# Pool's subtractions of 832 columns written as two instructions of 416

## The chip, the cores and the metric

The kernel runs on one core of a Trainium2 chip. The metric is the device time of one execution in microseconds (us). A core has a matrix engine (TensorE, PE in the profile; PEld is its loading of weights), VectorE (DVE), ScalarE (ACT), GpSimd (POOL, here called Pool) and a queue that issues DMAs (SyncE, SP). Each engine works through its own list of instructions in order and waits on semaphores for the others.

## The reference

A graph attention network of two layers, then a transformer block whose second half is a mixture of experts. All of it is float32.

```python
x = x + gat2(elu(gat1(layernorm(x))))     # 1250 nodes, 768 wide; layer 1 has 4 heads of 512
y = layernorm(x)
y = y + attention(layernorm(y, ln1))      # 12 heads of 64
y = y + moe(layernorm(y, ln2))            # 8 experts of 384, the best 2 of each token
out = x + y

# a graph layer:   alpha = softmax over the edges into a node of leaky_relu(s[src] + d[dst])
#                  out[dst] = sum of alpha * h[src]
# attention:       softmax(q k^T / 8) v, per head
```

## The kernel before

TensorE multiplies float16 here. To keep float32's accuracy, each matrix is held as two float16 halves: the high half is the value rounded, the low half is what the rounding left over (value - high). A product then takes three matmuls, high by high, high by low and low by high (`pair_product`, L74 to L76). So wherever values are made on the chip, somebody has to subtract the high half from the float32 value. The change concerns two places where Pool does that.

**Aggregation of the graph layers** (`EdgeWeights`, used by `aggregate_heads` for layer 1 and by `aggregate_nodes` for layer 2). The edges are held as dense tables of counts, so a layer is a softmax over all nodes. A unit is one head and one block of destination nodes (418, 416 or 416 of them in layer 1, 256 or 226 in layer 2); a step is a pair of source tiles of 128 nodes, so five steps make a unit. In a step ScalarE adds (L945), VectorE takes the larger of two sums (L952), ScalarE takes the exponent (L959), VectorE multiplies by the counts (L965), ScalarE writes the high half (L977), and Pool subtracts it, for both tiles at once, in `pool_lo` (L982). TensorE waits for the low half (`lo_ready`), and ScalarE may reuse a step's float32 slot six steps later, when it is there.

**Attention** (`attend`). The 12 heads go in 6 pairs. Pair i makes its probabilities in 30 slots (3 blocks of queries by 10 tiles of keys, both heads at once): TensorE makes the scores, ScalarE the exponents (L1812) and the high half (L1821), Pool or VectorE the low half (`split_weights`, L1697), TensorE multiplies by the values (L1987, L1992). `pools(n)` says which engine makes the low half of slot n: Pool in three of four slots in the middle of a pair, in one of three at its ends, in every second slot of the last pair; 110 slots of 180 are Pool's. Float32 values and halves lie in rings of four slots (`RING`), so ScalarE waits for the low half of slot n - 4.

In the same slots the next pair is prepared by "jobs": TensorE makes q, k and v, and, so that the exponents stay small, a first pass of scores whose maxima VectorE takes (L1867, out of PSUM). TensorE has two banks for jobs and waits for VectorE before it writes a bank again. VectorE also makes, in its one list in order: the low half of the weights of the pair after next (L1837, in three slots of a pair), copies of k and q (L1855), the finished heads, with a reciprocal (L1725), a product (L1728) and a low half (L1735), and, at the end of a pair, the maxima in the form in which TensorE uses them, the stack (L1880, L1884, two instructions each).

Of the kernel before, what the change touches and what calls it, by code (L numbers as in the profile page):

```python
# [20 lines left out]
ALU = mybir.AluOpType  # L21
# [30 lines left out]
def rows(t):  # L52

    return P if t < NT - 1 else LAST
# [835 lines left out]
class EdgeWeights:  # L890
# [88 lines left out]
    def pool_lo(self, pool, n):  # L979
        u, k, j, at, w, work = self.place(n)  # L980
        pool.wait_ge(self.hi_ready, n + 1)
        pool.tensor_tensor(self.lo[:, u % 2, k:k + 2, 0:w], work, self.hi[:, u % 2, k:k + 2, 0:w], ALU.subtract  # L982
                           ).then_inc(self.lo_ready, 1)

    ACT_STEPS, DVE_STEPS = 3, 2

# [605 lines left out]
def attend(nc, s, xt, w_qkv, w32, w_loaded, out_hi, out_lo):  # L1592
# [36 lines left out]
    RING = 4  # L1629
    with ExitStack() as scope:  # L1630
# [11 lines left out]
        work = sb("work", [P, RING, 2, 512], F32)  # L1642
        p_hi = sb("p_hi", [P, RING, 2, 512], F16)
        p_lo = sb("p_lo", [P, RING, 2, 512], F16)
# [13 lines left out]
        hi_ready = sem("hi_ready")  # L1658
        lo_ready = [sem(f"lo_ready{i}") for i in range(2)]
# [11 lines left out]
        def slot(n):  # L1671
            i, r = divmod(n, SLOTS)
            b, k = divmod(r, NT)
            return i, b, k, BLOCKS[b][0], BLOCKS[b][1], rows(k)

        def pools(n):

            i, r = divmod(n, SLOTS)
            if i == PAIRS - 1:
                return n % 2 == 1  # L1680
            return r % 4 != 0 if QK_JOBS <= r < QK_JOBS + MAX_SLOTS else r % 3 == 2
# [12 lines left out]
        def split_weights(eng, n):  # L1694
            i, b, k, at, w, r = slot(n)
            eng.wait_ge(hi_ready, n + 1)
            eng.tensor_tensor(p_lo[0:r, n % RING, :, 0:w], work[0:r, n % RING, :, 0:w], p_hi[0:r, n % RING, :, 0:w],  # L1697
                              ALU.subtract).then_inc(lo_ready[pools(n)], 1)
# [39 lines left out]
        @block.sync  # L1738
        def _(sp):
            for n in range(3 * PAIRS):  # L1740
                i, m = divmod(n, 3)
                if n < 2:

                    continue

                sp.wait_ge(w_lo_ready, n - 1)
                load_qkv(sp, w32, w_qkv, i, m, w_loaded[n % 2])

        @block.gpsimd
        def _(pool):  # L1750
            pool.memset(stack[:, :, :], 0.0).then_inc(zeroed, 1)
            pool.memset(maxima[:, :, :], 0.0).then_inc(zeroed, 1)
            pool.wait_ge(zeroed, 2)
            pool.wait_ge(stacks_zeroed, 2)
            for hd, b in ((0, 64), (1, 0)):
                pool.memset(k2[b:b + 1, :, hd, :], 1.0)
                ins = pool.memset(k2[b + 32:b + 33, :, hd, :], 1.0)
            ins.then_inc(constants_ready, 1)
            for n in range(PAIRS * SLOTS):
                if pools(n):  # L1760
                    split_weights(pool, n)

        @block.scalar
        def _(act):
# [972 lines left out]
```

## Time and profile before

| | |
|---|---|
| time, median of 3 runs | 2291.31 us (2290.48 to 2294.48) |
| the profiled execution | 2289.79 us, of which the profile's span is 2288.0 |
| PE busy | 1827.7 us, 80% |
| DVE busy | 1397.1 us, 61% |
| ACT busy | 987.9 us, 43% |
| POOL busy | 582.2 us, 25% |
| granted clock of PE, mean | 0.894 of full speed |

The profile shows one execution. Busy time is that of instructions, from start to end, so an instruction that stands still in the middle counts as busy. In a row of a timeline the first number is the start, the second the length, and a bracket at the end says how long the engine stood idle before it and whom it waited for. An idle engine costs nothing unless someone waits for what it has yet to do. Layer 1's aggregation lies from 454 to 760 us, layer 2's from 1016 to 1113, attention's slots from 1258 to 1851.

### The profile page before, as it was taken

The page shows a single profiled execution, that of the slowest core. Times are in us where ns is not written, and L with a number is a line of the kernel's source. Part 1 is how long each engine was busy: PE and PEld are TensorE (multiplying, and loading weights), DVE is VectorE, ACT ScalarE, POOL GpSimd, SP SyncE. Part 2 cuts the span into 40 slices and gives each one's busy share as a digit, 9 for nine tenths or more (in the row PEclk, how much of TensorE's full clock was granted, in tenths as well). Part 3 has the DMA queues.
Part 4 walks back from the last instruction along what each step waited for, and adds up shares of the span by engine and source line. Part 5 has one row for each costly group of instructions (what it writes and reads, how often), then busy time and mean ns, then how long its engine had stood idle before and what let it go on. Part 6 is the DMA issues. An engine that isn't in the chain of part 4 may idle for free. (4 is left out here: it accounts for less than half of the span.)

```text
span 2288.0 us, 31829 instructions
## 1 busy us (share of the span) xinstructions
PE 1827.7 (80%) x11858; PEld 998.6 (44%) x11859; DVE 1397.1 (61%) x2638; ACT 987.9 (43%) x1685; POOL 582.2 (25%) x479
## 2 busy tenths in 40 slices
PE   5757996289999699859867989898999976329992
PEld 2323443145555356535533545454545434315661
DVE  8996554787777431159546677677767644636324
ACT  0003214287777320056420666656666841425430
POOL 6970000053333100004010233332324410530004
PEclk9998996589999899959977999999999988559996
DMA  6002100001110252012000000000000011168436
GB/s 259 1 29 74 47 1 0 21 5 34 36 33 31 86 174 70 1 61 63 28 27 13 17 15 15 8 15 8 8 1 1 1 42 38 60 233 288 171 111 223
DMA packets 75096, 134.28 MB, mean 59 GB/s; under 512 B 10582, under 2 KB 42838, under 8 KB 74944
## 3 DMA queue, kind: packets, MB, share of 16 engines
q1 hardware_dynamic: 68960, 105.84, 13.6%
q0 software_dynamic: 5984, 26.39, 3.5%
q8 instruction: 98, 1.61, 0.3%
q14 instruction: 54, 0.44, 0.1%
HBM read 85.37 MB, written 46.83 MB: 58 GB/s over the span
## 5 line engine op out<-in xcount | busy, mean ns | idle before, releaser
L1697 POOL TENSOR_TENSOR a_p_lo<-a_work,a_p_hi 128x832 f16<-128x832 f32 (+3 forms) x110 | 196.4, 1789 | 474.7 <-ACT a_p_hi L1821 474.7
L982 POOL TENSOR_TENSOR x<-g_work,g_p_hi 128x832 f16<-128x832 f32 (+1 forms) x60 | 111.8, 1864 | 477.6 <-ACT g_p_hi L977 477.6
L1867 DVE TENSOR_REDUCE a_maxima<-bank 128x1 f32<-128x418 f32 x360 | 197.8, 586 | 31.7 <-PE bank L1952 27.4
L1812 ACT ACTIVATE a_work<-bank 128x416 f32<-128x416 f32 (+2 forms) x360 | 165.8, 513 | 54.5 <-PE bank L1974 53.5
L1821 ACT ACTIVATE a_p_hi<-a_work 128x832 f16<-128x832 f32 (+2 forms) x180 | 161.6, 898 | 5.2
L74 PE MATMUL bank<-g_p_hi,h_hi 128*128 128x416 f16 (+1 forms) x480 | 163.6, 341 | 0.0
L76 PE MATMUL bank<-g_p_hi,h_lo 128*128 128x416 f16 (+1 forms) x480 | 163.1, 340 | 0.0
L75 PE MATMUL bank<-x,h_hi 128*128 128x416 f16 (+1 forms) x480 | 163.0, 340 | 0.0
L1952 PE MATMUL bank<-a_k,a_q 128*128 128x418 f16 x360 | 120.2, 363 | 47.2 <-DVE a_maxima L1867 32.9
L381 POOL TENSOR_SCALAR e_one_src<-e_iota,e_table 125x128 f16<-125x128 f16 x192 | 136.6, 730 | 18.4 <-DVE e_table L445 18.4
L570 PE MATMUL bank<-e_one_key,e_one_src 125*128 125x240 f16 x640 | 102.0, 270 | 38.0 <-DVE e_one_src L469 29.3
L1973 PE MATMUL bank<-a_q,a_k 128*128 128x416 f16 (+2 forms) x360 | 125.1, 347 | 7.8 <-DVE a_q L1872 7.8
L1974 PE MATMUL bank<-a_q,a_k 128*128 128x416 f16 (+2 forms) x360 | 124.1, 345 | 0.0
L74 PE MATMUL bank<-p_w_hi,p_x_hi 128*128 128x384 f16 (+1 forms) x320 | 105.1, 328 | 21.8 <-DMA p_x_lo<-hidden_lo 21.8
L75 PE MATMUL bank<-p_w_lo,p_x_hi 128*128 128x384 f16 (+1 forms) x320 | 105.1, 328 | 0.0
L76 PE MATMUL bank<-p_w_hi,p_x_lo 128*128 128x384 f16 (+1 forms) x320 | 105.0, 328 | 0.0
L466 DVE TENSOR_SCALAR e_one_key<-e_iota,e_table 125x480 f16<-125x480 f16 x320 | 104.7, 366 | 0.1
L232 ACT ACT_TABLE_LOAD x2 | 2.6, 1283 | 230.6 <-PEq L301 164.5
L1697 DVE TENSOR_TENSOR a_p_lo<-a_work,a_p_hi 128x832 f16<-128x832 f32 (+1 forms) x70 | 71.7, 1024 | 43.2 <-ACT a_p_hi L1821 42.3
L74 PE MATMUL bank<-x,xt_hi 128*128 128x512 f16 x240 | 91.5, 381 | 7.8 <-DVE x L668 7.8
L775 DVE CUSTOM_DVE_ANT_0 m_shifted<-m_mask,x 128x1280 f32<-128x1280 bf16 (+1 forms) x50 | 74.6, 1492 | 34.3 <-ACT m_mask L870 21.7
L1952 PEld LDWEIGHTS bank<-a_k,a_q 128*128 128x128 f16 x360 | 35.9, 101 | 133.3 <-DVE a_maxima L1867 94.2
(341 smaller groups left out, 4792.0 us busy)
## 6 DMA issues: line engine op xcount, KB each, us to landing
x_w<-in_L_ffn_W SPq DMA_DIRECT2D x48, 384.0 KB, 4.1
slot_rows<-e_zeros SPq DMA_DIRECT2D x1, 10368.0 KB, 37.0
x_row<-slot_rows SPq DMA_DIRECT2D x27, 384.0 KB, 3.4
slot_out<-x_y SPq DMA_DIRECT2D x27, 384.0 KB, 2.4
x<-in_x SPq DMA_DIRECT2D x2, 3456.0 KB
qkv_w<-in_L_ffn_Wqkv SPq DMA_DIRECT2D x18, 384.0 KB, 3.5
w<-in_L_gnn_W SPq DMA_DIRECT2D x4, 1536.0 KB, 6.8
w<-in_L_gnn_W SPq DMA_DIRECT2D x16, 384.0 KB, 5.5
```

The costliest lines, as they stand in the source:

```text
L74: pe.matmul(out, lhs_hi, rhs_hi, start=first, stop=False)
L75: pe.matmul(out, lhs_hi, rhs_lo, start=False, stop=False)
L76: return pe.matmul(out, lhs_lo, rhs_hi, start=False, stop=last)
L381: pool.tensor_scalar(one_src[0:TILE_E, j, :], iota[0:TILE_E, 0:P], table[0:TILE_E, g, 1, j:j + 1], None, ALU.is_equal).then_inc(src_onehot ...
L982: pool.tensor_tensor(self.lo[:, u % 2, k:k + 2, 0:w], work, self.hi[:, u % 2, k:k + 2, 0:w], ALU.subtract).then_inc(self.lo_ready, 1)
L1697: eng.tensor_tensor(p_lo[0:r, n % RING, :, 0:w], work[0:r, n % RING, :, 0:w], p_hi[0:r, n % RING, :, 0:w], ALU.subtract).then_inc(lo_ready ...
L1812: ins = act.activation(work[0:r, n % RING, hd, 0:w], s.ps[2 * (n % 2) + hd][0:r, 0:w], ACT.Exp, scale=scale)
L1821: act.activation(p_hi[0:r, n % RING, :, 0:w], work[0:r, n % RING, :, 0:w], ACT.Copy).then_inc(hi_ready, 1)
L1867: ins = dve.tensor_reduce(maxima[0:rows(t), hd * NT + t, g:g + 1], bank[0:rows(t), 0:BLOCKS[g][1]], AX.X, ALU.max)
L1952: ins = pe.matmul(bank[0:rows(t), 0:w], q1[:, i % 2, hd, t * P:t * P + rows(t)], k1[:, i % 2, hd, at:at + w], start=True, stop=True)
L1973: pe.matmul(out, k1[:, i % 2, hd, keys], q1[:, i % 2, hd, at:at + w], start=True, stop=False)
L1974: ins = pe.matmul(out, k2[:, i % 2, hd, keys], q2[:, i % 2, hd, at:at + w], start=False, stop=True)
```

## The change

`pool_lo` gives Pool one instruction for each of the two source tiles, and attention one for each of the two heads of a slot, in place of one instruction for both. In layer 1 and in attention that makes two of 416 or 418 columns from one of 832 or 836, in layer 2 two of 256 or 226 from one of 512 or 452. Pool waits once before the two, as before, and tells the others once, after the second. Nothing else is moved, and VectorE's own share of the subtractions in attention stays one instruction (`split_weights`). Pool's list grows by 60 + 25 + 110 = 195 instructions.

```diff
--- before.py
+++ after.py
@@ -979,8 +979,10 @@
     def pool_lo(self, pool, n):
         u, k, j, at, w, work = self.place(n)
         pool.wait_ge(self.hi_ready, n + 1)
-        pool.tensor_tensor(self.lo[:, u % 2, k:k + 2, 0:w], work, self.hi[:, u % 2, k:k + 2, 0:w], ALU.subtract
-                           ).then_inc(self.lo_ready, 1)
+        for i in range(2):
+            ins = pool.tensor_tensor(self.lo[:, u % 2, k + i, 0:w], work[:, i, :], self.hi[:, u % 2, k + i, 0:w],
+                                     ALU.subtract)
+        ins.then_inc(self.lo_ready, 1)
 
     ACT_STEPS, DVE_STEPS = 3, 2
 
@@ -1758,7 +1760,12 @@
             ins.then_inc(constants_ready, 1)
             for n in range(PAIRS * SLOTS):
                 if pools(n):
-                    split_weights(pool, n)
+                    i, b, k, at, w, r = slot(n)
+                    pool.wait_ge(hi_ready, n + 1)
+                    for hd in range(2):
+                        ins = pool.tensor_tensor(p_lo[0:r, n % RING, hd, 0:w], work[0:r, n % RING, hd, 0:w],
+                                                 p_hi[0:r, n % RING, hd, 0:w], ALU.subtract)
+                    ins.then_inc(lo_ready[1], 1)
 
         @block.scalar
         def _(act):
```

`wait_lo` counts `lo_ready[1]` by slots, so a slot still raises it once.

## Rows read from the trace of the kernel before

**Rows 1.** The page, costliest groups: Pool's subtractions in attention and aggregation
```profile
L1697 POOL TENSOR_TENSOR a_p_lo<-a_work,a_p_hi 128x832 f16<-128x832 f32 (+3 forms) x110 | 196.4, 1789 | 474.7 <-ACT a_p_hi L1821 474.7
L982 POOL TENSOR_TENSOR x<-g_work,g_p_hi 128x832 f16<-128x832 f32 (+1 forms) x60 | 111.8, 1864 | 477.6 <-ACT g_p_hi L977 477.6
```

**Rows 2.** Busy time by stretch: stretch, its length, then PE, PEld, DVE, ACT, POOL, clock
```profile
455.00:760.00 305.00, 294.33 (x1590) 157.69 (x1591) 227.31 (x316) 230.14 (x369) 111.78 (x60) 0.97 0.09 29
1471.00:1578.10 107.10, 97.67 (x780) 51.60 (x778) 78.00 (x123) 67.91 (x119) 34.01 (x20) 1.00 0.04 12
```

**Rows 3.** Waits of TensorE in attention: total us, times, longest
```profile
PE bank L1952 <- DVE a_maxima L1867: 28.1, 27, 2.4
PE bank L1987 <- POOL a_p_lo L1697: 1.4, 1, 1.4
```

**Rows 4.** Timeline, one place of pair 3, and the last hole like it
```profile
1533.23 1.76 POOL L1697 TENSOR_TENSOR a_p_lo<-a_work,a_p_hi 128x832 f16<-128x832 f32 x1 [4.39 <-ACT a_p_hi L1821]
1533.27 2.54 DVE L1837 SCALAR_TENSOR_TENSOR a_w_lo<-qkv_w,a_w_hi 128x768 f16<-128x768 f32 x1
1536.37 0.35 PE L1952 MATMUL bank<-a_k,a_q 128*128 128x416 f16 x1 [1.59 <-DVE a_maxima L1867]
...
1643.55 0.35 PE L1952 MATMUL bank<-a_k,a_q 128*128 128x416 f16 x1 [1.59 <-DVE a_maxima L1867]
```

**Rows 5.** Timeline, another place of pair 3, and the last hole like it
```profile
1543.91 1.76 POOL L1697 TENSOR_TENSOR a_p_lo<-a_work,a_p_hi 128x832 f16<-128x832 f32 x1 [6.48 <-ACT a_p_hi L1821]
1544.43 1.69 DVE L1735 TENSOR_TENSOR heads_lo<-a_value,heads_hi 128x418 f16<-128x418 f32 x1
1546.68 0.35 PE L1952 MATMUL bank<-a_k,a_q 128*128 128x416 f16 x1 [0.74 <-DVE a_maxima L1867]
...
1760.82 0.35 PE L1952 MATMUL bank<-a_k,a_q 128*128 128x416 f16 x1 [0.74 <-DVE a_maxima L1867]
```

**Rows 6.** Timeline, the stack's write near the end of pair 3
```profile
1569.94 1.77 POOL L1697 TENSOR_TENSOR a_p_lo<-a_work,a_p_hi 128x832 f16<-128x832 f32 x1 [0.71 <-ACT a_p_hi L1821]
1570.55 1.20 DVE L1880 TENSOR_SCALAR a_stack<-a_greatest 128x10 f16<-128x10 f32 x1
1572.30 0.22 PE L1958 MATMUL bank<-ident,a_stack 128*128 128x128 f16 x1 [0.15 <-DVE a_stack L1884]
```

**Rows 7.** Two lines' instructions: count, min/median/max ns, first and last start
```profile
L1837 DVE SCALAR_TENSOR_TENSOR a_w_lo<-qkv_w,a_w_hi x18: 894/949/2548, 1162.2 to 1659.5; 128x768 f16<-128x768 f32 x18
L1735 DVE TENSOR_TENSOR heads_lo<-a_value,heads_hi x18: 585/1143/1969, 1327.1 to 1855.3; 128x416 f16<-128x416 f32 x12, 128x418 f16<-128x418 f32 x6
```

**Rows 8.** Timeline, Pool and VectorE in the norm before the experts
```profile
1940.65 2.50 POOL L2139 TENSOR_TENSOR arena<-x_w,arena 128x768 f16<-128x768 f32 x1 [91.05 <-ACT arena L2134]
1941.57 2.40 DVE L207 SCALAR_TENSOR_TENSOR arena<-x,n_moments,n_row_gain_bias 128x768 f32<-128x768 f32 x1
1943.11 4.66 POOL L2139 TENSOR_TENSOR arena<-x_w,arena 128x768 f16<-128x768 f32 x2
```

**Rows 9.** Pool's subtractions by shape: busy us, mean ns; and two in a row
```profile
L1697 POOL TENSOR_TENSOR a_p_lo<-a_work,a_p_hi 128x836 f16<-128x836 f32 x24 | 42.5, 1775 | 225.9 <-ACT a_p_hi L1821 225.9
L982 POOL TENSOR_TENSOR g_p_lo<-g_work,g_p_hi 128x452 f16<-128x452 f32 x5 | 5.1, 1043 | 9.4 <-ACT g_p_hi L977 9.4
...
1558.53 3.51 POOL L1697 TENSOR_TENSOR a_p_lo<-a_work,a_p_hi 128x832 f16<-128x832 f32 x2 [2.39 <-ACT a_p_hi L1821]
```

**Rows 10.** Timeline, where a stage of the graph layers waits for Pool
```profile
463.24 2.37 POOL L982 TENSOR_TENSOR x<-g_work,g_p_hi 128x836 f16<-128x836 f32 x1 [304.08 <-ACT g_p_hi L977]
...
1054.20 0.34 PE L74 MATMUL bank<-h_hi,g_p_hi 128*128 128x384 f16 x1 [0.17 <-POOL g_p_lo L982]
```

**Rows 11.** Timeline, a copy of k behind a Pool subtraction in pair 3
```profile
1500.97 1.78 POOL L1697 TENSOR_TENSOR a_p_lo<-a_work,a_p_hi 128x836 f16<-128x836 f32 x1 [13.42 <-ACT a_p_hi L1821]
1502.83 0.22 DVE L1855 COPY a_k<-a_k 64x256 f16<-64x256 f16 x1
1503.87 0.34 PE L1952 MATMUL bank<-a_k,a_q 128*128 128x418 f16 x1 [0.49 <-DVE a_k L1855]
```

## Prediction

> **What bounds the kernel now.** The page comes first: Pool is busy a quarter of the span, and its two groups of subtractions wait for ScalarE far longer than they work [rows 1]. So Pool is nowhere short of time, and a dearer Pool instruction costs only where somebody waits for its last bit. The busy time by stretch says where the change can act at all [rows 2]. In the first layer's aggregation TensorE works 294 of 305 us; in a middle pair of attention heads (1471 to 1578.1) it works 97.7 of 107.1, with no other engine near that. So in a pair some 9.4 us of TensorE's time are holes. The list of waits says whom TensorE waits for in attention: 28.1 us, the most of all, for VectorE's maxima, and once, 1.4 us, for a low half by Pool [rows 3]. The chain of work that ended last reaches back only into the experts, behind all that the change touches, so TensorE's holes are the measure here.
>
> Next: why VectorE is late with the maxima. The timelines of VectorE, Pool and TensorE side by side show it at two places of a pair. At 1533.27 VectorE starts the low half of the weights (L1837), 0.04 us after a Pool subtraction has started. It ends at 1535.81, 0.82 after Pool's end at 1534.99, and takes 2.54 us; TensorE then lacks a maximum for 1.59 [rows 4]. The same instruction has a median of 0.949 [rows 7]. At 1544.43 the low half of the finished heads (L1735) starts inside a Pool subtraction, ends 0.45 after it, takes 1.69 where its shortest takes 0.585, and TensorE waits 0.74 [rows 5, 7]. Two engines that touch no common data wait for one another: some VectorE instructions stand still until Pool's whole instruction is over. It happens with two operands in SBUF; the maxima, which read PSUM, never get longer. The stack write (L1880) is caught too: 1.20 us for ten columns [rows 6].
>
> This repeats. The 1.6 hole stands in pairs 1 to 4 (the fifth and sixth split no weights for a later pair), the last at 1643.55 [rows 4]; the 0.74 hole stands in pairs 1 to 5, the last at 1760.82 [rows 5], and the 0.15 hole behind the stack likewise [rows 6]: 4, 5 and 5 times.
>
> **The change, part by part.** It puts a seam in the middle of each Pool subtraction. Length of a half: 836 columns take 1775 ns and 452 take 1043 [rows 9], so (1775 - 1043) / 384 = 1.906 ns a column and 1043 - 452 x 1.906 = 182 ns besides; 416 columns: 974 ns. Bounds: above, the row of 452 (1043); below, in proportion to the columns, 1043 x 416/452 = 960. Two Pool instructions in a row take 3.51 us where each takes 1.765, so they overlap by 0.02 or so [rows 9]. A pair of halves is then 1.92 instead of 1.77: +0.15 (by the bounds +0.12 to +0.29).
>
> Does VectorE get in at the seam? The nearest rows are in the norm before the experts, where Pool has subtractions ready one behind another and VectorE wants to go on: Pool starts at 1940.65, VectorE's next starts at 1941.57 and ends at 1943.97, and Pool's next, started at 1943.11, takes part of a 4.66 us couple instead of 2 x 1.64 [rows 8] (1.64 is what 768 columns take by the line above). So VectorE passed between two Pool instructions, although the second was ready. I take it that it does so at the seam.
>
> *Weights' low half, 4 times.* It begins when the first half ends, 1.77 - 0.97 = 0.79 earlier. VectorE's later maxima come 0.79 earlier, and the hole shrinks from 1.59 to 0.80: -3.2 us. Nothing hides this: the extra in VectorE's instruction (2.54 - 0.95 = 1.59) and the hole are equal. Bounds: 0 (not let in) and -6.4 (VectorE comes first, as it misses doing by 0.04).
>
> *Heads' low half, 5 times.* Begun at 1544.43, it can go on at 1544.88 instead of 1545.67, so 0.79 earlier; the hole is only 0.74: -3.7 us. The longest of its kind (1969 ns in [rows 7], one in a pair) has no hole behind it and gives nothing.
>
> *Stack, 5 times.* Two short writes follow each other there. The first gets through at the seam, the second asks when Pool's second half has the way, and ends with it: 1571.71 + 0.15. So +0.12 each after the little that now lies between, +0.6 us. If both slip through, the hole of 0.15 goes: -0.75.
>
> *Tails of Pool's pairs.* Pool ends 0.15 later. In each pair a copy (L1855, 1502.83) starts 0.08 after Pool's end at 1502.75 and would now wait some 0.08; behind it TensorE has a hole of 0.49 that waits for that copy's sequel [rows 11]: 5 x 0.08 = +0.4 us (0 to +0.75).
>
> *Where a low half is awaited.* The first of the aggregation (Pool from 463.24, with all of TensorE's work of that stage behind it), the tenth step of the node aggregation (the last hole that waits for Pool there ends at 1054.20 [rows 10]), and the very last of attention [rows 3]: three times +0.15 = +0.45. In the node aggregation VectorE has two-operand work all the time, so there it wins at one half what it loses at the other; I keep -0.5 to +0.9 for it. Elsewhere a later low half costs nothing: in attention nobody but TensorE, that one time, is seen to wait for Pool, and in the aggregation TensorE's own work covers it. If that cover went, +0.15 at each of 110 pairs in attention would be +16 us.
>
> Sum: -3.2 - 3.7 + 0.6 + 0.4 + 0.45 = -5.4 us. Against the profiled execution (2288.0 of span, 2289.79 in all) that is 2284.4; its time lies 1.5 below the median, so for the median 2291.31 - 5.4 = 2285.9. The later stages start that much earlier and keep their lengths.
>
> **Rivals.** *Shut out at the seam.* The second half has nothing to wait for and begins a little before the first has ended, so VectorE may find the way held without a break. Then each of the 14 collisions lasts 0.15 longer (+2.1), with tails and ends +0.4 and +0.45: +2.95 us, 2294.3, slower than before. It decides if VectorE's weights' low half ends 0.82 after the end of the second half and not of the first. Against it stand the rows of the norm, where Pool's next was ready too.
>
> The Trainium skill, GPSIMD Engine Reference, section Instruction dispatch, says that consecutive Pool instructions are no barrier between Pool's cores, each of which starts its share of the next as soon as its own share is done. By that rule there need be no moment in which all of Pool has let go, and the time would be the 2294.3 of this rival; by the rows of the norm it is 2285.9. The trace speaks against the rule having this effect, though its couples there are separate subtractions with waits of their own.
>
> *Relief that doesn't arrive.* TensorE comes earlier and waits longer at the next hole (2.4 us for the maxima behind a reciprocal is the longest). Then the -6.9 falls away and the dearer parts stay: 2291.3 to 2292.8. Against it: VectorE stands before those later instructions waiting for TensorE or ScalarE, so they move along.
>
> *VectorE first.* If Pool starts 0.04 later or VectorE as much earlier, the weights' low half doesn't collide: 4 x 0.80 more, 2282.7. But the order of 0.04 is the same in all four pairs.
>
> **How the numbers follow.** The forecast has 0.68, with its own range from -3 (seam of less use, stack and tails dear) to -7.2 (stack freed, tails nothing): 2284.1 to 2288.3. Shut out 0.12, no arrival 0.13, VectorE first 0.05, anything else 0.02. The range 2282.0 to 2291.5 holds nearly all of the forecast, VectorE first, and most of no arrival: about 0.81. Faster or slower means by over 0.2%, 4.6 us, about what a measurement of this kernel can tell from no change. The forecast lies close to that bound: 0.49 of its 0.68 beyond it, with VectorE first 0.54. Slower by that much needs the shut-out with dearer halves: 0.06. The rest, 0.40, is within.
>
> **What would show it.** In the profile after: halves of 0.97 and pairs of about 1.92; L1837's longest near 1.75 instead of 2.55 and the hole behind it 0.8; L1735's at most 1.2 and no hole behind it; L1880 first short, then long; attention shorter by about 5.5 us and every other stage the same to 0.5. Wrong it would be if L1837 still takes 2.5 or more, if the holes move elsewhere in the pair with its length unchanged, or if ScalarE or TensorE are seen waiting for Pool inside a pair.

## The result, and the profile after

The kernel with halves takes 2279.32 us (median of 7 runs, 2276.87 to 2285.1), the kernel before, run beside it, 2292.34 (2290.48 to 2294.48): a ratio of 0.9949 [0.9936, 0.9962]. It is faster by 13.0 us (8.7 to 14.7 by the ratio's interval), where 5.4 were forecast, and lies below the forecast's range. The profiled execution took 2277.68 us, 2275.9 of it span, against 2289.79 and 2288.0 before.

The page's groups of Pool, which answer to [rows 1]: twice as many instructions, at 1011 and 1043 ns instead of 1789 and 1864.

```profile
L1766 POOL TENSOR_TENSOR a_p_lo<-a_work,a_p_hi 128x416 f16<-128x416 f32 (+3 forms) x220 | 216.9, 1011 | 445.2 <-ACT a_p_hi L1828 445.2
L983 POOL TENSOR_TENSOR x<-g_work,g_p_hi 128x416 f16<-128x416 f32 (+1 forms) x120 | 122.6, 1043 | 467.7 <-ACT g_p_hi L977 466.9
```

The timeline after (start, length, engine, and in brackets the idle time before it) at the three places of pair 3 that [rows 4 to 6] show of before, and at attention's end. L1844 is the low half of the weights, L1737 that of the heads, L1887 and L1891 are the stack, L1959 and L1965 are TensorE's matmuls behind them.

```profile
1531.85 0.97 POOL L1766 TENSOR_TENSOR a_p_lo<-a_work,a_p_hi 128x416 f16<-128x416 f32 x1 [4.25 <-ACT a_p_hi L1828]
1531.88 1.76 DVE L1844 SCALAR_TENSOR_TENSOR a_w_lo<-qkv_w,a_w_hi 128x768 f16<-128x768 f32 x1
1534.19 0.35 PE L1959 MATMUL bank<-a_k,a_q 128*128 128x416 f16 x1 [0.81 <-DVE a_maxima L1874]
...
1541.74 2.26 POOL L1766 TENSOR_TENSOR a_p_lo<-a_work,a_p_hi 128x416 f16<-128x416 f32 x2 [5.41 <-ACT a_p_hi L1828]
1542.25 0.91 DVE L1737 TENSOR_TENSOR heads_lo<-a_value,heads_hi 128x418 f16<-128x418 f32 x1
1543.72 0.35 PE L1959 MATMUL bank<-a_k,a_q 128*128 128x416 f16 x1
...
1566.97 0.98 POOL L1766 TENSOR_TENSOR a_p_lo<-a_work,a_p_hi 128x416 f16<-128x416 f32 x1 [0.56 <-ACT a_p_hi L1828]
1567.58 0.41 DVE L1887 TENSOR_SCALAR a_stack<-a_greatest 128x10 f16<-128x10 f32 x1
1567.88 0.18 DVE L1887 TENSOR_SCALAR a_stack<-a_greatest 128x10 f16<-128x10 f32 x1
1567.90 0.98 POOL L1766 TENSOR_TENSOR a_p_lo<-a_work,a_p_hi 128x416 f16<-128x416 f32 x1
1568.10 0.84 DVE L1891 SCALAR_TENSOR_TENSOR a_stack<-a_greatest,a_stack 128x10 f16<-128x10 f32 x1
1569.17 0.33 PE L1965 MATMUL bank<-ident,a_stack 128*128 128x128 f16 x3
...
1842.44 0.37 PE L1994 MATMUL bank<-a_p_hi,a_v_hi 98*64 98x416 f16 x2 [1.53 <-POOL a_p_lo L1766]
```

L1844 ends at 1533.64, 0.82 after the first half's end at 1532.82: VectorE got in at the seam. The hole behind it is 0.81 instead of 1.59. Behind L1737 and behind the stack a row without a bracket stands where holes of 0.74 and 0.15 were. At the end TensorE waits 1.53 for Pool instead of 1.40.

TensorE's waits in attention after (us in total, times, longest), beside [rows 3]:

```profile
PE bank L1959 <- DVE a_maxima L1874: 20.6, 18, 2.4
...
PE bank L1959 <- DVE a_k L1862: 2.5, 5, 0.5
...
PE bank L1994 <- POOL a_p_lo L1766: 1.5, 1, 1.5
```

The maxima cost 20.6 us instead of 28.1, in 18 holes instead of 27. That is 7.5 us; the time fell by 13.0. Most of the rest is in TensorE's own busy time. Busy time by stretch (stretch, length, PE, PEld, DVE, ACT, POOL, granted clock) before: all of attention, from the first exponent to the last product with values; pair 2; and four stretches of 3.4 us.

```profile
1260.60:1850.70 590.10, 544.48 (x4289) 282.08 (x4287) 409.43 (x635) 390.80 (x687) 196.41 (x110) 0.99 0.03 8
...
1362.30:1471.00 108.70, 99.33 (x780) 52.17 (x782) 78.04 (x123) 67.99 (x120) 34.14 (x20) 0.98 0.04 12
...
1347.80:1351.20 3.40, 3.40 (x16) 1.15 (x14) 2.27 (x4) 2.26 (x4) 0.74 (x1) 0.50 0.00 0
1457.00:1460.40 3.40, 3.40 (x16) 1.30 (x15) 2.31 (x4) 2.16 (x4) 1.57 (x1) 0.50 0.00 0
1672.10:1675.50 3.40, 3.40 (x16) 1.18 (x14) 2.54 (x4) 2.25 (x4) 0.35 (x1) 0.50 0.02 5
1777.90:1781.30 3.40, 3.40 (x15) 1.42 (x15) 2.87 (x5) 1.72 (x3) 0.00 (x0) 0.50 0.00 0
```

The same after: all of attention, pairs 2 and 3, and the two stretches of this kind that are left.

```profile
1264.30:1843.50 579.20, 541.17 (x4290) 281.28 (x4288) 399.66 (x635) 390.97 (x686) 216.93 (x220) 0.99 0.03 9
1362.90:1469.60 106.70, 99.05 (x780) 52.05 (x780) 75.92 (x123) 67.99 (x120) 37.90 (x39) 0.98 0.04 12
1469.60:1575.00 105.40, 97.70 (x780) 51.63 (x780) 75.72 (x123) 67.97 (x119) 37.90 (x39) 1.00 0.04 12
...
1454.30:1457.70 3.40, 2.92 (x11) 1.10 (x13) 3.07 (x6) 0.94 (x3) 0.00 (x0) 0.51 0.00 0
1771.80:1775.20 3.40, 3.40 (x16) 1.38 (x16) 2.23 (x4) 2.08 (x4) 1.65 (x2) 0.50 0.00 0
```

In the short stretches the granted clock is 0.50: TensorE runs at 1.2 GHz instead of 2.4. Each lies within some 1.5 us of the end of the hole of 2.4 us that the maxima leave behind a reciprocal in each of the first five pairs, and only there; but not every such hole has one. A stretch costs about 1.66 us: pair 2 before works 99.33 us at clock 0.98, pair 3 works 97.67 at 1.00 [rows 2]; the kernels below put it between 1.3 and 1.8. There were 4 and are 2. So attention is 10.90 us shorter, of which 7.59 is idle time (45.62 to 38.03, length less PE's busy time) and 3.31 is busy time, which is the two stretches. The span shrank by 12.1; the other 1.2 lie in stages that differ as much between two executions of one program (first experiment).

### The profile page after: what moved, and what is told of

Read it like the earlier page. It is cut to its first block and busy times, and to the rows that moved or that the text cites. A ratio compares the mean times of both kernels' runs of the same rounds, so it can differ in the third digit from the quotient of the medians.

```text
span 2275.9 us, 32024 instructions
## 1 busy us (share of the span) xinstructions
PE 1825.9 (80%) x11858; PEld 997.7 (44%) x11859; DVE 1386.7 (61%) x2638; ACT 989.0 (43%) x1685; POOL 616.8 (27%) x674
## 3 DMA queue, kind: packets, MB, share of 16 engines
q1 hardware_dynamic: 68960, 105.84, 13.7%
## 5 line engine op out<-in xcount | busy, mean ns | idle before, releaser
L1766 POOL TENSOR_TENSOR a_p_lo<-a_work,a_p_hi 128x416 f16<-128x416 f32 (+3 forms) x220 | 216.9, 1011 | 445.2 <-ACT a_p_hi L1828 445.2
L983 POOL TENSOR_TENSOR x<-g_work,g_p_hi 128x416 f16<-128x416 f32 (+1 forms) x120 | 122.6, 1043 | 467.7 <-ACT g_p_hi L977 466.9
L1959 PE MATMUL bank<-a_k,a_q 128*128 128x418 f16 x360 | 120.7, 364 | 39.5 <-DVE a_maxima L1874 23.2
L74 PE MATMUL bank<-x,xt_hi 128*128 128x512 f16 x240 | 91.7, 382 | 7.8 <-DVE x L668 7.8
L75 PE MATMUL bank<-x,xt_hi 128*128 128x512 f16 x240 | 91.6, 382 | 0.0
```

The lines of the kernel that those rows point to most:

```text
L74: pe.matmul(out, lhs_hi, rhs_hi, start=first, stop=False)
L75: pe.matmul(out, lhs_hi, rhs_lo, start=False, stop=False)
L983: ins = pool.tensor_tensor(self.lo[:, u % 2, k + i, 0:w], work[:, i, :], self.hi[:, u % 2, k + i, 0:w], ALU.subtract)
L1766: ins = pool.tensor_tensor(p_lo[0:r, n % RING, hd, 0:w], work[0:r, n % RING, hd, 0:w], p_hi[0:r, n % RING, hd, 0:w], ALU.subtract)
L1959: ins = pe.matmul(bank[0:rows(t), 0:w], q1[:, i % 2, hd, t * P:t * P + rows(t)], k1[:, i % 2, hd, at:at + w], start=True, stop=True)
```

## The experiments

Every profile was read in the same way: attention's length, PE's busy time in it, the difference (idle), and the number of stretches at clock 0.5 inside it. The ratio is to the kernel before, run beside the kernel on the same chip. (In the rows of e3, e4, e8 and e12 five or six matmul records of 4290 are missing, which makes about 1 us of busy time look idle.)

| kernel | median us | ratio [95%] | length | PE busy | idle | at 0.5 |
|---|---|---|---|---|---|---|
| before (profile) | 2292.34 | 1 | 590.10 | 544.48 | 45.62 | 4 |
| after (profile) | 2279.32 | 0.9949 [0.9936, 0.9962] | 579.20 | 541.17 | 38.03 | 2 |
| e1 before again | 2291.40 | 0.9999 [0.999, 1.0009] | 590.10 | 544.51 | 45.59 | 4 |
| e2 attention only | 2278.10 | 0.994 [0.9925, 0.9955] | 579.20 | 541.14 | 38.06 | 2 |
| e3 aggregation only | 2292.36 | 0.9998 [0.9988, 1.0008] | 590.00 | 543.47 | 46.53 | 4 |
| e4 after again | 2281.06 | 0.9953 [0.9939, 0.9968] | 577.70 | 538.61 | 39.09 | 1 |
| e5 meeting slots | 2277.07 | 0.9945 [0.9932, 0.9958] | 579.20 | 541.25 | 37.95 | 2 |
| e6 other slots | 2290.26 | 0.9998 [0.9988, 1.0008] | 590.30 | 544.56 | 45.74 | 4 |
| e7 reciprocal in two | 2306.22 | 1.0074 [1.0059, 1.0088] | 605.80 | 547.50 | 58.30 | 5 |
| e8 that, and halves | 2295.85 | 1.0028 [1.0019, 1.0037] | 597.20 | 547.50 | 49.70 | 6 |
| e9 short reciprocal | 2265.48 | 0.9901 [0.9887, 0.9915] | 568.40 | 538.70 | 29.70 | 0 |
| e10 that, and halves | 2256.90 | 0.9866 [0.9851, 0.9881] | 560.30 | 538.51 | 21.79 | 0 |
| e11 meeting slots in four | 2278.11 | 0.9958 [0.9946, 0.997] | 576.80 | 541.10 | 35.70 | 2 |
| e12 weights elsewhere | 2277.93 | 0.996 [0.9945, 0.9974] | 577.50 | 537.12 | 40.38 | 0 |
| e13 whole, 4 more matmuls | 2294.72 | 1.0007 [0.9998, 1.0017] | 593.90 | 548.32 | 45.58 | 4 |
| e14 whole, 8 more | 2297.37 | 1.0024 [1.0013, 1.0035] | 595.20 | 549.36 | 45.84 | 2 |
| e15 halves, 4 more | 2287.61 | 0.9978 [0.9966, 0.999] | 586.40 | 548.38 | 38.02 | 4 |
| e16 halves, 8 more | 2292.17 | 0.9995 [0.9984, 1.0006] | 587.70 | 549.59 | 38.11 | 2 |

### Which of the two places, and is it chance

`e1_before_again` takes both edits back, `e2_attention_only` that in `pool_lo`, `e3_aggregation_only` that in attention, `e4_after_again` is the kernel after. The edit of e2:

```diff
-        for i in range(2):
-            ins = pool.tensor_tensor(self.lo[:, u % 2, k + i, 0:w], work[:, i, :], self.hi[:, u % 2, k + i, 0:w],
-                                     ALU.subtract)
-        ins.then_inc(self.lo_ready, 1)
+        pool.tensor_tensor(self.lo[:, u % 2, k:k + 2, 0:w], work, self.hi[:, u % 2, k:k + 2, 0:w], ALU.subtract
+                           ).then_inc(self.lo_ready, 1)
```

> The kernel before once more, unchanged. Every theory: ratio 1.000, within 0.2%. What it is for is a second profile: if the half-clock stretches of 3.4 us inside the attention pairs (four in the first profile of before, two in that of the change) come by chance, their number differs from four here; if they belong to the kernel, there are four again.

> Only attention's subtractions are in two. Theory (VectorE gets in at the seam, TensorE's holes shrink): the holes behind the weights' low half 0.8 instead of 1.6, behind the heads' low half and the stack none, together -7.7 us in the pairs, +0.13 at attention's end, and a clock that dips less often, up to -3.4 more: -8 to -11 us, 2281 to 2284. Rival (a good part of the 12 us comes from the aggregation): -5 us or less, 2287 or more.

> Only the two aggregations' subtractions are in two. Theory: no hole of TensorE shrinks there, the first low half of each layer comes later: +0.3 to +2 us, within 0.2%. Rival (the aggregation brings a part of the 12 us): -3 to -6 us.

> The changed kernel once more, beside the others on one chip. Theory: the sum of the two halves, -7 to -11 us, with 2 to 5 dips of the clock in attention. Rival (chance of the first seven runs): -5 us, the forecast's own number.

All of the gain is attention's: e2 has it whole, e3 none. e1's attention is as long as before's, though its span was 2292.3 and not 2288.0: the other stages vary by 4 us from one execution to the next, so of a profile's span only attention's part is read here. e4 is the same program as after and had one stretch at 0.5 instead of two: how many there are isn't quite fixed by the program, and one is fewer than the two to five expected. e2 gained 13 us, more than the 8 to 11 expected.

### Which slots

`e5_meeting_slots` keeps the halves in 15 of Pool's 110 slots alone, those at the three places (14, 17 and 26 of the first five pairs); `e6_other_slots` in the other 95. Aggregation is whole in both, as in all that follow.

```diff
+                    if i == PAIRS - 1 or n % SLOTS not in (14, 17, 26):
+                        split_weights(pool, n)
+                        continue
...
```

> In attention only the slots at places 14, 17 and 26 of pairs 1 to 5 are subtracted in two: the 15 of Pool's 110 in which VectorE's weights' low half, heads' low half and stack meet Pool. Theory (the seam helps where the two engines meet, nowhere else): the whole gain of attention in two, 45.6 us of holes in the pairs down to 38, 0.994 of before. Rival (shorter Pool instructions help everywhere alike): 15/110 of it, -2 us, 0.999.

> All of attention's subtractions in two but those 15. Theory: the holes of before, 45.6 us, and its time, 1.000, at most 0.1 us more at attention's end. Rival: 95/110 of the gain, -11 us, 0.995.

TensorE's largest group of waits in attention, e5:

```profile
PE bank L1960 <- DVE a_maxima L1875: 20.6, 18, 2.4
```

and e6:

```profile
PE bank L1960 <- DVE a_maxima L1875: 27.5, 23, 2.4
```

Fifteen halved slots give what all of them give (579.20 us, 20.6 of waits), the 95 others nothing. So the gain comes from the collisions at the three places, and when these are relieved the stretches at 0.5 go from 4 to 2 as well; whether directly or by the shorter pairs, this doesn't tell.

### The long hole, and what follows it

If the stretches at 0.5 come with the hole of 2.4 us behind the reciprocal, they should change with it. `e7_reciprocal_in_two` leaves Pool's subtractions whole and writes the reciprocal as two, one slot apart; `e8_reciprocal_and_subtraction` has attention's halves too.

```diff
+        def invert_lead(dve, nb):
+            w = BLOCKS[nb % len(BLOCKS)][1]
+            dve.wait_ge(den_copied, nb + 1)
+            dve.reciprocal(inverse[:, 0:w // 2], inverse[:, 0:w // 2])
+
         def finish_value(dve, nb):
             w = BLOCKS[nb % len(BLOCKS)][1]
-            dve.wait_ge(den_copied, nb + 1)
-            dve.reciprocal(inverse[:, 0:w], inverse[:, 0:w]).then_inc(inverse_ready, 1)
+            dve.reciprocal(inverse[:, w // 2:w], inverse[:, w // 2:w]).then_inc(inverse_ready, 1)
...
                 if k == 3 and n > NT:
+                    invert_lead(dve, n // NT - 1)
+                if k == 4 and n > NT:
                     finish_value(dve, n // NT - 1)
...
```

> Subtractions as before; VectorE's reciprocal of a block (2.75 us, in front of TensorE's longest hole of a pair, 2.4 us) goes as two halves, in two slots. Theory of the clock (the half-clock stretches of 3.4 us follow this longest hole): the hole falls to 1.0 or less and the four stretches are gone: 5 x 1.4 + 4 x 1.65 = -13 us. Rival (the stretches come of the sum of holes in a pair or of chance): -7 us and some stretches left.

> The reciprocal in two as well as attention's subtractions in two. Theory of the clock: no stretch at half clock in either of the two, so against the kernel with only the reciprocal in two the subtractions bring their holes alone, -7.6 us; against before -20 us. Rival: they bring 11 to 13 us here too.

It went the other way. Two holes of TensorE in e7's timeline, at the place of the weights' low half and behind the reciprocal, and in front of each what VectorE and Pool did (L1841 is the weights' low half, L1729 the second half of a reciprocal, L1732 the product with it):

```profile
1426.63 0.95 DVE L1841 SCALAR_TENSOR_TENSOR a_w_lo<-qkv_w,a_w_hi 128x768 f16<-128x768 f32 x1
1427.49 1.46 DVE L1729 RECIPROCAL a_inverse<-a_inverse 128x209 f32<-128x209 f32 x1
1430.21 0.35 PE L1959 MATMUL bank<-a_k,a_q 128*128 128x416 f16 x1 [2.10 <-DVE a_maxima L1871]
...
1460.96 1.75 POOL L1697 TENSOR_TENSOR a_p_lo<-a_work,a_p_hi 128x832 f16<-128x832 f32 x1 [3.45 <-ACT a_p_hi L1825]
1461.25 1.91 DVE L1732 TENSOR_TENSOR a_value<-a_value,a_inverse 128x416 f32<-128x416 f32 x1
1463.72 0.35 PE L1959 MATMUL bank<-a_k,a_q 128*128 128x416 f16 x1 [3.38 <-DVE a_maxima L1871]
```

The holes grew from 1.59 to 2.10 and from 2.42 to 3.38, and stretches at 0.5 came behind holes of both kinds. The weights' low half no longer meets Pool here (0.95 us), but half a reciprocal now stands behind it; and the product behind the reciprocal, moved by one slot, does meet Pool (1.91 us). The halves took 58.30 to 49.70 us idle from this kernel, 8.6 less (some 9.5 without the missing records of e8), and 0.0046 of the ratio, though with six stretches for five. Part of it comes of another collision than in the first kernel: the product takes 1.13 in e8, and the hole behind it is 2.59.

`e9_short_reciprocal` therefore shortens the reciprocal instead, and leaves out the rest of the normalisation, so that the values differ and only attention's own time can be compared; `e10_short_reciprocal_and_subtraction` adds the halves.

```diff
-            act.activation(inverse[:, 0:w], DEN[:, 0:w], ACT.Copy).then_inc(den_copied, 1)
+            act.activation(inverse[:, 0:w], DEN[:, 0:w], ACT.Copy, scale=1 / N).then_inc(den_copied, 1)
...
-            dve.reciprocal(inverse[:, 0:w], inverse[:, 0:w]).then_inc(inverse_ready, 1)
+            dve.reciprocal(inverse[:, 0:32], inverse[:, 0:32]).then_inc(inverse_ready, 1)
```

> Subtractions as before; the reciprocal of a block's denominators is taken of 32 columns instead of 416 or 418, and the denominators are scaled by 1/1250 so that values stay finite: the rest of the normalisation is left out, and the experts get other tokens, so attention's own time is what counts. Theory of the clock (the half-clock stretches in the pairs follow the 2.4 us hole behind the reciprocal): that hole is gone, no stretch is left, attention 590 - 5 x (2.4 + 0.6) - 4 x 1.65 = 568 to 572 us. Rival (they come of the holes at large): some stretches stay, behind the 1.6 us hole.

> The same with attention's subtractions in two. Theory of the clock: no stretch here either, so attention is shorter than in the run before this one by the holes alone, 7 to 8 us, and not by 11. Rival: by 10 us or more.

The waits for the maxima in e9, and those for q at a pair's start, which all kernels here have:

```profile
PE bank L1952 <- DVE a_maxima L1867: 14.2, 19, 1.0
PE bank L1973 <- DVE a_q L1872: 6.9, 5, 1.4
```

and in e10:

```profile
PE bank L1957 <- DVE a_maxima L1872: 7.1, 14, 0.9
```

The hole behind the reciprocal is 1.0 us in e9, the longest other 1.4, and there is no stretch at 0.5, halves or not, and PE works 538.6 us in attention: 5.8 less than before's with four, 2.6 less than after's with two. With the clock out of the game the halves are worth 29.70 - 21.79 = 7.9 us of idle time and 8.1 of attention's length. These are not the same collisions, though. VectorE reaches the weights' low half before Pool starts in both kernels, and the hole of 1.59 is gone without any halves; in its place the product behind the reciprocal (L1728, 0.59 us in the kernel before) meets Pool. In e9:

```profile
1418.49 0.95 DVE L1837 SCALAR_TENSOR_TENSOR a_w_lo<-qkv_w,a_w_hi 128x768 f16<-128x768 f32 x1
1418.97 2.10 POOL L1697 TENSOR_TENSOR a_p_lo<-a_work,a_p_hi 128x832 f16<-128x832 f32 x1 [4.40 <-ACT a_p_hi L1821]
...
1444.53 1.59 DVE L1728 TENSOR_TENSOR a_value<-a_value,a_inverse 128x416 f32<-128x416 f32 x1
1446.68 0.35 PE L1952 MATMUL bank<-a_k,a_q 128*128 128x416 f16 x1 [1.02 <-DVE a_maxima L1867]
```

and in e10:

```profile
1441.86 0.92 DVE L1728 TENSOR_TENSOR a_value<-a_value,a_inverse 128x416 f32<-128x416 f32 x1
1443.34 0.35 PE L1957 MATMUL bank<-a_k,a_q 128*128 128x416 f16 x1 [0.34 <-DVE a_maxima L1872]
```

So 5 x (1.02 - 0.34) = 3.4 us of the 7.9 come from the product, and the rest from the heads' low half and the stack. That a seam relieves a collision is confirmed, at a fourth place too; that the sum lies so near the change's 7.6 is chance. And since two kinds of holes went at once, e9 doesn't tell which of them took the stretches away.

### Two more edits at the meeting places

`e11_meeting_slots_in_four` is e5 with four pieces of 208 instead of two halves; `e12_weights_elsewhere` is e5 with the weights' low half two slots later, away from Pool's subtraction.

```diff
+                    for q in range(4):
+                        hd, piece = q // 2, slice(q % 2 * 208, 208 if q % 2 == 0 else w)
...
-    SPLIT_SLOTS = {9: 0, 13: 1, 19: 2}
+    SPLIT_SLOTS = {9: 0, 15: 1, 19: 2}
```

> The 15 meeting slots in four pieces of 208 or 210 columns instead of two of 416 or 418. Theory (VectorE waits for the end of the piece that Pool has begun): a piece is 182 + 208 x 1.906 = 578 ns, so the hole behind the weights' low half is 0.81 - 0.40 = 0.41 us, 4 x 0.40 = -1.6 us against the two pieces; the others stay without a hole. Rival (Pool keeps the way over a run of pieces and lets go after two): holes as with two pieces or larger.

> The 15 meeting slots in two, and the second weights' low half in place 15 of a pair instead of 13, ahead of a slot that VectorE subtracts itself, so that it doesn't meet Pool at all. Theory: the hole of 0.81 behind it is gone in four pairs, -3.2 us against the 15 slots alone, 2274. Rival (another instruction of VectorE's fills the hole's place): 0.

TensorE behind the weights' low half in e11:

```profile
1424.60 0.35 PE L1961 MATMUL bank<-a_k,a_q 128*128 128x416 f16 x1 [0.41 <-DVE a_maxima L1876]
```

and in e12 at the two holes that are new, and behind the reciprocal:

```profile
1432.32 0.35 PE L1960 MATMUL bank<-a_k,a_q 128*128 128x416 f16 x1 [0.95 <-DVE a_maxima L1875]
1434.98 0.35 PE L1960 MATMUL bank<-a_k,a_q 128*128 128x416 f16 x1 [0.25 <-DVE a_maxima L1875]
...
1452.74 0.35 PE L1960 MATMUL bank<-a_k,a_q 128*128 128x416 f16 x1 [2.42 <-DVE a_maxima L1875]
```

In four, the hole is 0.41: 1.59 whole, 0.81 in halves, each time shorter by what the first piece is shorter. 2.2 us less idle time don't show in the ratio beyond its interval. In e12 the hole of 0.81 is gone, but the heads' low half now meets Pool, and holes of 0.95 and 0.25 take its place; nothing is gained on time. But e12's hole of 2.42 us is as long as ever, in every pair, and no stretch at 0.5 follows any of them. So the long hole's length alone doesn't decide.

### What decides how many stretches there are

Two theories were left. The smaller holes, by which halves and whole differ, decide; or the place in time where the long hole falls does, and shorter pairs have moved it. Repeating a score matmul at each pair's start moves the holes in time and leaves their lengths (1.60 and 2.42 us in e13 and e14): `e13_whole_and_4_matmuls`, `e14_whole_and_8_matmuls`, and with attention's halves `e15_halves_and_4_matmuls`, `e16_halves_and_8_matmuls` (8 in place of 4 in e14 and e16).

```diff
+                    for _ in range(4 if n % SLOTS == 0 and hd == 0 else 0):
+                        pe.matmul(out, k1[:, i % 2, hd, keys], q1[:, i % 2, hd, at:at + w], start=True, stop=True)
```

> The kernel before, with the first score matmul of each pair done 4 times more (0.18 us each, the same numbers again, 4.2 us over six pairs). No hole changes; the pairs are 0.7 us longer. If the half-clock stretches come of the holes (their sum or size), there are four as before, and attention takes 594. If they come of where in time the long hole happens to fall, their number changes, by 1.65 us each.

> The same with 8 more (8.5 us over six pairs). Holes theory: four stretches, attention 598.5. Place theory: another number than four in this run or in the one with 4 more; with one or two, attention is near 594.

> Attention's subtractions in two, with 4 more matmuls in a pair. Holes theory: one or two stretches as in every run with halves in two so far, attention 583. Place theory: any number, three or more among them.

> Attention's subtractions in two, with 8 more matmuls in a pair. Holes theory: one or two stretches, attention 587.5. Place theory: any number, three or more here or in the run with 4 more.

All of attention by stretch, e13:

```profile
1263.60:1857.50 593.90, 548.32 (x4312) 284.46 (x4310) 409.69 (x635) 390.78 (x687) 196.60 (x110) 0.99 0.03 8
```

e14:

```profile
1264.00:1859.20 595.20, 549.36 (x4336) 285.83 (x4334) 409.30 (x635) 391.06 (x686) 196.46 (x110) 0.99 0.03 8
```

e15:

```profile
1263.90:1850.30 586.40, 548.38 (x4313) 284.54 (x4311) 399.74 (x636) 391.05 (x688) 216.61 (x220) 0.99 0.03 9
```

e16:

```profile
1261.10:1848.80 587.70, 549.59 (x4336) 285.57 (x4333) 399.46 (x635) 391.06 (x686) 216.59 (x220) 0.99 0.03 9
```

Whole with 4 more and halves with 4 more have four stretches, with 8 more both have two. The idle time is 45.6 to 45.8 with whole subtractions and 38.0 to 38.1 with halves, whatever the number of stretches. Halves can have four and whole ones two: e13 and e16 would fit the holes theory as well, e14 and e15 refute it.

That it is the place can be read from the granted clock. In each profile all starts of stretches at half clock, from the graph layers to the experts, keep to evenly spaced instants, to within 0.001 us, and these lie differently against the program in each execution. The fourteen profiles with the hole of 2.42 us hold 70 such holes. In 37 an instant of this kind lies between 0.5 us before the hole's end and 1.5 us after it, and all 37 are followed by a stretch that starts at it; in 33 none does, and none of these is followed. So an edit, or an execution, that shifts the holes against the instants changes the count.

The busy time also bears the price of a stretch out: 8 more matmuls raise it by 8.42 us from after to e16, two stretches each, but by 4.88 from before to e14, which has two fewer; (8.42 - 4.88) / 2 = 1.8 us each. And where the numbers are equal, the halves are worth 7.5 us of attention's length in both couples (593.90 to 586.40, 595.20 to 587.70) and 0.0029 of the ratio in both (1.0007 to 0.9978, 1.0024 to 0.9995), against 0.0051 between before and after. One profile stands for each kernel here, and e4 shows that the count can differ by one between executions; still, the four profiles with attention whole and nothing else changed (before, e1, e3, e6) have four each, and those with halves (after, e2, e4, e5) one or two.

## Why the prediction was wrong

Its mechanism was right and its number was not: 13.0 us were gained, 5.4 forecast. By its own steps:

**VectorE gets in at the seam** was right, and with it *weights' low half*: 4 x (1.59 - 0.81) = -3.1 us, forecast -3.2; and *heads' low half*: the hole of 0.74 is gone five times, -3.7 as forecast. The Trainium skill's rule that consecutive Pool instructions are no barrier between Pool's cores (GPSIMD Engine Reference, section Instruction dispatch), by which VectorE might be shut out, has no such effect here: L1844 ends 0.82 after the first half's end, as it ended 0.82 after the whole instruction's [rows 4].

***Stack*** had the wrong sign. The second short write doesn't ask too late: both get through (0.41 and 0.18 us), and only the write with two operands behind them stands for 0.84. The hole is gone: -0.75 instead of +0.6. I had written this as the other possibility and taken the dearer one.

***Tails*** cost nothing: TensorE's five holes behind the copy of k are 0.49 us each, as before [rows 11]. Forecast +0.4.

***Awaited lows***: the last wait of attention grew by 0.13 (1.40 to 1.53), forecast 0.15; the first one of the aggregation is 12.9 us in both profiles. In the node aggregation TensorE's waits for Pool went from 12.3 to 13.7 us in the profiles; in time e3 shows nothing of it.

In attention these steps came to -5.75 by the forecast (without the aggregation's 0.3) and to -7.6 in the profile. The lower bound that the prediction kept (-7.2 for all) was nearly right for that.

**The step that failed is the sum.** It was made from TensorE's holes alone and held TensorE's busy time in attention constant; that fell from 544.48 to 541.17 us. Everything was priced on pair 3, whose clock is 1.00 [rows 2]; the row of pair 2, 1.6 us longer at 0.98, says that TensorE's work itself takes longer in some pairs. With the shorter pairs the long holes fall elsewhere against the instants at which a stretch can start, two of the four stretches at half clock fell away, and 3.3 us with them. No term, bound or rival of the prediction covered that, so the range ended at 2282.0, and 2279.3 lay below it. e13 to e16 and the 70 holes show that it is the place and not the halves: this part of the gain isn't owed to the change as such, and another edit that moves attention by 4 us takes it back (e15: four stretches again, with the halves in).

**The rivals.** Shut out at the seam, and relief that doesn't arrive, are both refuted: attention got shorter by more than the relieved holes. VectorE first didn't happen: L1844 starts 0.03 after Pool, as it started 0.04 after it before. In e7 and e9, where VectorE does come first, the weights' low half takes 0.95.

**What stays open**: why before and after differ by 0.0051 where equal numbers of stretches give 0.0029: two stretches, 3.3 us, are 0.0014 of that, and the remaining 0.0008 lies within the intervals. So do the 2.1 us between the medians' 13.0 and the 10.9 by which attention got shorter in the profiles.

## What to carry to other kernels

Where two engines block one another for whole instructions, a seam in the longer instruction, at the few places where they meet, is worth what the first piece is shorter, up to the length of the hole behind it, and costs next to nothing where nobody waits for its end (here 15 slots of 110 do all the work). Look at a stage's busy time beside its holes, stage by stage and repeat by repeat, before pricing an edit on one repeat: where the granted clock differs between repeats, moving the holes in time can change the busy time too (here by 3.3 us, beside 7.6 us of holes). And to size such an edit, run it with and without at several offsets in time, rather than once.

## What the runs showed of the hardware that was not expected

A half that lets VectorE through takes longer itself: the couple beside L1737 lasts 2.26 us, where the median couple of the same profile takes 1.91, and nobody noticed, since TensorE waits for Pool only at attention's end. The Trainium skill (SBUF — State Buffer, section Who interferes with whom) says that a VectorE instruction with two inputs in SBUF contends with a Pool instruction that reads SBUF, through ports that are held by an exclusive lock. L1844 agrees, with one half as the instruction: it ends 0.82 after the first half, little less than the 0.95 that it takes alone. In e9, where VectorE is first, it is Pool's subtraction that gets longer (2.10 instead of 1.76). At the stack a short write with one operand began at 1567.88 and ended at 1568.06, although Pool's second half begins at 1567.90, before its first ended at 1567.95, and only the next write, with two operands, stood until 1568.94, 0.06 after Pool's end. Whether the one operand is what let the short write through isn't shown: the same line took 1.20 us before [rows 6].

A hole of 2.4 us was followed by 3.4 us at half clock in four pairs, two, one or none, at nearly the same holes; cut to 1.0 us and less (e9, e10), with the hole of 1.59 gone too, it never was.
